# Eight-row attention and feed-forward block: query tiles for two pairs, one transpose for a batch's maxima, part of the rescaling on GpSimd

### Which function is being tuned?

```python
x = x + L0_xattn(layernorm(x), ctx, Wq, Wk, Wv, Wo)      # 32 query heads, 8 key/value heads of 16, softmax over keys
x = x + L0_ffn(layernorm(x), weight, bias, lora_A, lora_B, starts)
x = x + L1_xattn(layernorm(x), ctx, Wq, bq, Wk, bk, Wv, bv)   # 16 heads of 32
x = x + L1_ffn(layernorm(x), W_base, b_base, enc0, enc1, coefs0, coefs1, mask0, mask1)

# in L1_xattn, with Q, K, V of shape (8 * 16, 128, 32):
scores = einsum('bqd,bkd->bqk', Q, K) / sqrt(32)
attn = softmax(scores, axis=0)          # over all 128 (row, head) pairs, not over keys
res = einsum('bqk,bkd->bqd', attn, V)
```

### What was edited?

The tiles of split queries of the first attention hold four rows in place of two. The maxima of a row lie as 32 columns side by side, so that `MT` is one transpose of 128x32 in place of four of 128x8. TensorE runs four products on a preset tile before its list begins, no longer waits for the identity matrix ahead of everything, and the first key/value product waits for one chunk of weights at a time. Seven of the 16 `NM` steps go to GpSimd, for which VectorE writes the factors in SBUF as well (a product of 128x128 for each group). The lists of all engines and the banks are laid out anew; for instance the value products `V1` of rows 0 and 1 now stand ahead of `PV1` of rows 4 and 5, where they stood behind `F1` of row 7 (`V1.0`) and of row 5 (`V1.1`). Some waits name more steps, since the order of those steps changed. The diff is cut to the core.

```diff
--- before.py
+++ after.py
+WARM = 4
...
-LX.4 LC.0.0 LW.wkv.0 LX.1 LX.5 LW.wkv.1 LC.0.1 LX.0 LI LW.wq0.0 LW.wq0.1 LX.2 LC.0.2 LX.3 LW.wq0.2 LW.wq0.3 LS
...
+LW.wkv.0 LC.0.0 LX.0 LW.wkv.1 LC.0.1 LX.1 LI LW.wq0.0 LW.wq0.1 LX.2 LX.3 LC.0.2 LW.wq0.2 LW.wq0.3 LX.4 LS
...
-XT.0.1:0 V0.0:1 XT.0.0:3 V0.1:0 K0.0:1 Q0.0.0:2 Q0.0.1:0 MX.0.0:5 XT.0.3:2 MX.0.3:4 XT.0.2:3 V0.2:0 MX.0.1:5
...
-XT.2.6:3 SM.9:0 XT.2.7:2 K1.11:1 S1.10:5 Q1.13:0 Q1.12:3 S1.11:4 K1.12:1 SM.10:0 K1.13:3 K1.15:2 SM.11:0 S1.12:5
-Q1.14:3 K1.14:0 V1.6:1 S1.13:4 Q1.15:0 SM.12:0 V1.7:3 SM.13:0 S1.14:5 WM:0 S1.15:4 SM.14:0 WE.0:1 WE.1:2 SM.15:0
-V1.4:1 WE.2:3 WE.3:1 V1.2:3 V1.5:1 PV1.6:2 PV1.7:1 OX1.6:0 OX1.7:3 V1.3:2 PV1.4:1 OX1.4:1 XT.3.6:3 PV1.5:2
-F1.6:3 OX1.5:0 XT.3.7:2 PV1.2:1 PV1.3:0 F1.7:2 OX1.2:0 XT.3.4:1 V1.0:3 XT.3.5:2 OX1.3:1 F1.4:0 F1.5:1 V1.1:0
-XT.3.2:3 PV1.0:2 PV1.1:1 OX1.0:0 XT.3.3:3 OX1.1:2 F1.2:0 XT.3.0:3 F1.3:1 XT.3.1:3 F1.0:0 F1.1:1
...
+XT.0.0:3 V0.0:1 XT.0.1:2 V0.1:3 Q0.0.0:1 K0.0:3 Q0.0.1:2 XT.0.2:1 XT.0.3:0 V0.2:3 MX.0.1:5 MX.0.0:4 Q0.1.0:1
...
+S1.12:5 K1.14:2 S1.13:4 K1.15:3 SM.12:0 SM.13:0 WM:0 S1.14:5 S1.15:4 SM.14:0 WE.0:1 SM.15:0 V1.6:2 V1.7:1 V1.4:0
+WE.1:3 V1.5:2 WE.2:1 V1.2:3 PV1.6:2 PV1.7:0 V1.3:1 OX1.6:2 V1.0:3 OX1.7:1 WE.3:2 V1.1:0 PV1.4:2 PV1.5:1 OX1.4:0
+XT.3.6:2 OX1.5:3 PV1.2:1 PV1.3:0 XT.3.7:1 F1.6:2 OX1.2:0 F1.7:1 XT.3.4:3 PV1.0:2 OX1.3:0 PV1.1:1 OX1.0:2
+XT.3.5:0 F1.4:3 OX1.1:2 XT.3.2:0 F1.5:1 XT.3.3:0 F1.2:2 XT.3.0:0 F1.3:3 XT.3.1:0 F1.0:1 F1.1:3
 """
 
...
-SET.2 LNs.0.1 CL.0.0 LNs.0.5 LNs.0.0 XT.0.1 L.wq0.0 LNn.0.0 LNs.0.4 LNs.0.2 XT.0.0 C0 LNs.0.3 K0.0 L.wq0.2
...
-S1.15 WE.0 WE.1 FM.3 V1.4 WE.2 WE.3 FZ.3 FF.3 V1.2 NM.15 NM.12 NM.13 NM.14 V1.5 FF.2 NM.8 NM.11 OX1.6 NM.9 NM.10
-OX1.7 LNs.3.6 FF.1 LNs.3.7 V1.3 NM.5 XT.3.6 OX1.4 NM.4 NM.6 NM.7 OX1.5 XT.3.7 LNs.3.4 FF.0 F1.6 LNs.3.5 NM.0
...
+SET.2 L.wkv.0 LNs.0.0 SET.3 LNs.0.1 CL.0.0 LNn.0.0 L.wkv.1 LNs.0.2 XT.0.0 LNs.0.3 XT.0.1 L.wq0.2 C0 L.wq0.3
...
+FF.3 V1.4 V1.7 NM.14 WE.1 V1.5 NM.15 FF.2 WE.2 V1.2 NM.9 FF.1 CL.2.0 NM.7 NM.10 V1.3 OX1.6 NM.6 LNs.3.6 OX1.7
+WE.3 LNs.3.7 V1.0 V1.1 NM.5 OX1.4 FF.0 XT.3.6 LNs.3.4 L.wbase.3 XT.3.7 NM.3 OX1.5 F1.6 LNs.3.5 NM.2 OX1.2 F1.7
+XT.3.4 OX1.3 LNs.3.2 LNs.3.3 XT.3.5 OX1.0 LNn.3.3 OX1.1 F1.4 XT.3.2 LNs.3.0 XT.3.3 LNs.3.1 F1.5 LNn.3.1 XT.3.0
...
+ZP.14 ZP.15 CL.2.5 L.wbase.0 CL.2.2 NM.12 NM.13 CL.2.3 NM.8 NM.4 CL.2.1 NM.11 LNs.3.6 L.wbase.1 LNs.3.7
+L.wbase.2 XB.6 XB.7 NM.0 LNs.3.4 NM.1 LNs.3.5 LNs.3.2 LNs.3.3 XB.4 LNs.3.0 XB.5 LNs.3.1 XB.2 XB.3 XB.0 XB.1
 """
...
 KMS = numbered(POOL_ORDER, "KM")
-NMS = numbered(DVE_ORDER, "NM")
...
 
-            Q_h, Q_l = s1("Q_h", [2, REP, P], F32R), s1("Q_l", [2, REP, P], F32R)
-            mx = s1("mx", [2, REP, KVH])
-            negmax = s1("negmax", [2, D], F32R)
+            Q_h, Q_l = s1("Q_h", [4, REP, P], F32R), s1("Q_l", [4, REP, P], F32R)
+            mx = s1("mx", [2, KVH * REP])
...
+        nm_dve, nm_pool = sem("nm_dve"), sem("nm_pool")
         xb_ready = sem("xb_ready")
...
+
+        def scaled(eng, step):
+
+            if step in NMS:
+                eng.wait_ge(nm_dve, NMS[step] + 1)
+            else:
+                eng.wait_ge(nm_pool, NMS_POOL[step] + 1)
 
...
-                                         src[e * HALF:(e + 1) * HALF, b % 2, :, :].rearrange("p r q -> p (r q)").bitcast(F32)
+                                         src[e * HALF:(e + 1) * HALF, b % 4, :, :].rearrange("p r q -> p (r q)").bitcast(F32)
                                          ).then_inc(qs_loaded[b % 2], 16)
...
@@ -559,12 +567,16 @@
 
         @block.tensor
         def _(pe):
-            pe.wait_ge(ident_loaded, 16)
+            pe.wait_ge(v0_set, 2)
+            for _ in range(WARM):
+                pe.matmul(ps[:, 2 * NG - 1, :], V0[:, 0, 0:4, :].rearrange("p g d -> p (g d)"),
+                          V0[:, 0:2, :, :].rearrange("p b g d -> p (b g d)"), start=True, stop=True)
             for step in PE_ORDER:
                 kind = step[0]
                 if kind == "XT":
                     n = XN[step]
...
                     dst = take(pe, step)
-                    for k in range(2):
-                        chunk_split(pe, ("wkv", k))
                     ctx_split(pe, 0, b)
-                    last = project(pe, dst[:, 0:2 * P],
-                                   lambda c: (ctxT_h[:, c, b % 2, :], ctxT_l[:, c, b % 2, :]),
-                                   lambda c: (wkv_h[:, c, :], wkv_l[:, c, :]))
+                    for c in range(C):
+                        chunk_split(pe, ("wkv", c // 2))
+                        last = passes(pe, dst[:, 0:2 * P], (ctxT_h[:, c, b % 2, :], ctxT_l[:, c, b % 2, :]),
+                                      (wkv_h[:, c, :], wkv_l[:, c, :]), start=(c == 0), stop=(c == C - 1))
                     last.then_inc(psum_full, 1)
...
-                        last = pe.matmul(dst[:, k, :], Q_h[half, b % 2, r, :],
+                        last = pe.matmul(dst[:, k, :], Q_h[half, b % 4, r, :],
                                          KM_h[half, b % 2, :, :].rearrange("p g k -> p (g k)"),
...
-                    for r in range(REP):
-                        last = pe.transpose(dst[0:KVH, r * P:(r + 1) * P], mx[:, b % 2, r, :], ident[:, :])
-                    last.then_inc(psum_full, 1)
+                    pe.transpose(dst[0:KVH * REP, 0:P], mx[:, b % 2, :], ident[:, :]).then_inc(psum_full, 1)
                 elif kind == "ST":
...
-                        pe.wait_ge(nm_dve, NMS[("NM", b // 2 * C + c)] + 1)
+                        scaled(pe, ("NM", b // 2 * C + c))
...
-                    if p:
+                    if p >= 2:
 
                         for k in range(2):
-                            act.wait_ge(qs_loaded[k], 16 * 6 * p)
-                        all_filled(act, [("MX", b, r) for b in (2 * p - 2, 2 * p - 1) for r in (2 * half, 2 * half + 1)])
-                    act.activation(Q_h[:, :, 2 * half:2 * half + 2, :],
+                            act.wait_ge(qs_loaded[k], 16 * 6 * (p - 1))
+                        all_filled(act, [("MX", b, r) for b in (2 * p - 4, 2 * p - 3) for r in (2 * half, 2 * half + 1)])
+                    act.activation(Q_h[:, 2 * p % 4:2 * p % 4 + 2, 2 * half:2 * half + 2, :],
                                    place(step).rearrange("p (r b q) -> p b r q", r=2, b=2),
...
-                    act.activation(negmax[0:KVH, b % 2, :], place(step)[0:KVH, :], ACT.Copy,
+                    act.activation(negmax[0:KVH * REP, b % 2, :], place(step)[0:KVH * REP, 0:P], ACT.Copy,
...
-                    dve.tensor_tensor(fac(p), E[:, p, 1:1 + C, :], R[:, :].unsqueeze(1).broadcast_to([P, C, P]), ALU.mult).then_inc(fac_ready, 1)
+                    dve.tensor_tensor(fac(p), E[:, p, 1:1 + C, :], R[:, :].unsqueeze(1).broadcast_to([P, C, P]),
+                                      ALU.mult).then_inc(fac_ready, 1)
+                    for c in range(C):
+                        if ("NM", C * p + c) in NMS_POOL:
+                            dve.wait_ge(fac_ready, n + 1)
+                            dve.tensor_tensor(E[:, p, 1 + c, :], E[:, p, 1 + c, :], R[:, :],
+                                              ALU.mult).then_inc(fac_copied, 1)
                 elif kind == "NM":
...
+                elif kind == "NM":
+                    g = step[1]
+                    pool.wait_ge(fac_copied, sum(s[1] >= g // C * C for s in NMS_POOL))
+                    pool.tensor_tensor(P1[:, g, :, :], P1[:, g, :, :],
+                                       E[:, g // C, 1 + g % C, :].unsqueeze(1).broadcast_to([P, T, P]),
+                                       ALU.mult).then_inc(nm_pool, 1)
```

More of the change, by code:

```diff
@@ L46 @@
-QX.10 QX.11 LW.dft.0 QX.12 QX.13 LW.dft.1 LC.2.4 LW.dft.2 LW.dft.3 QX.14 QX.15 LC.2.5 LW.wbase.0 LW.wbase.1
-LW.wbase.2 LW.wbase.3 LC.2.2 LC.2.3 LB LC.2.0 LC.2.1 OUT.6 OUT.7 OUT.4 OUT.5 OUT.2 OUT.3 OUT.0 OUT.1
+LW.wkv.0 LC.0.0 LX.0 LW.wkv.1 LC.0.1 LX.1 LI LW.wq0.0 LW.wq0.1 LX.2 LX.3 LC.0.2 LW.wq0.2 LW.wq0.3 LX.4 LS
+LW.wo.0 LW.wo.1 LX.5 LW.wo.2 LW.wo.3 LC.0.3 LW.la.0 KL.0 LC.0.4 LX.6 LW.lb.0 LX.7 QL.0 LC.0.5 DM.0 LW.w0.0 QL.1
+LW.w0.1 DM.1 LC.0.6 LW.w0.2 LC.0.7 QL.2 KL.1 DM.2 QL.3 LW.w0.3 DM.3 LW.wk1.0 QL.4 LC.1.0 KL.2 LW.wk1.1 LC.1.1
@@ L48 @@
+LW.wk1.2 LW.wk1.3 DM.4 LW.wq1.0 QL.5 DM.5 LW.wq1.1 KL.3 LW.wq1.2 LC.1.2 QL.6 DM.6 QL.7 DM.7 LC.1.3 LW.wq1.3 QX.0
+QX.1 QX.2 LW.wv1.0 QX.3 QX.4 LC.1.4 LC.1.5 LW.wv1.1 QX.5 QX.6 LW.wv1.2 QX.7 LC.1.6 QX.8 LL LW.wv1.3 LC.1.7 QX.9
+QX.10 QX.11 QX.12 LW.dft.0 QX.13 LC.2.4 LW.dft.1 LC.2.5 LW.dft.2 QX.14 LW.dft.3 QX.15 LW.wbase.0 LC.2.2
+LW.wbase.1 LW.wbase.2 LC.2.3 LC.2.0 LC.2.1 LW.wbase.3 LB OUT.6 OUT.4 OUT.7 OUT.5 OUT.2 OUT.3 OUT.0 OUT.1
 """
 PE_TEXT = """
-XT.0.1:0 V0.0:1 XT.0.0:3 V0.1:0 K0.0:1 Q0.0.0:2 Q0.0.1:0 MX.0.0:5 XT.0.3:2 MX.0.3:4 XT.0.2:3 V0.2:0 MX.0.1:5
@@ L52 @@
[L52 to L61, removed]
@@ new lines @@
+MX.1.2:5 MX.0.2:4 V0.3:2 MX.0.3:5 Q0.1.1:0 MX.1.3:4 K0.1:2 MT.0:1 MX.1.1:5 XT.0.4:3 MX.1.0:4 XT.0.5:1 ST.0.0:5
```

(58 more changed lines are left out.)

67 lines of the change are left out of this document (19 added, 48 removed).

### What does the profiler show before the change?

How to read it: one execution, slowest core, us unless ns; L and a number is a source line. 1 busy time by engine, 2 the same in 40 slices (tenths; PEclk the granted TensorE clock), 3 DMA queues, 4 the chain that set the end, 5 groups by cost and what they waited for, 6 DMA issues and landing times.

```text
span 340.5 us, 6066 instructions
## 1 busy us (share of the span) xinstructions
PE 312.1 (92%) x2072; PEld 240.3 (71%) x2072; DVE 243.1 (71%) x364; ACT 163.0 (48%) x268; POOL 148.3 (44%) x195
## 2 busy tenths in 40 slices
...
GB/s 239 251 68 155 128 223 135 111 78 166 88 193 17 157 35 122 65 0 94 31 57 99 34 110 154 46 124 66 45 174 76 156 21 72 33 2 62 62 33 92
DMA packets 32239, 32.98 MB, mean 97 GB/s; under 512 B 4074, under 2 KB 21226, under 8 KB 32210
## 3 DMA queue, kind: packets, MB, share of 16 engines
...
## 4 chain that ended last, share of the span: by engine, by line
PE 81%; issue 6%; DVE 5%; POOL 5%; ACT 3%; POOLq 0%; ACTq 0%; DVEq 0%
PE ps L429 18%; PE ps L431 17%; PE ps L430 17%; PE ps L649 5%; PE ps L570 4%; PE ps L638 3%; PE ps L615 3%; PE ps L657 2%; PE ps L732 2%; PE ps L751 2%; POOL slot_l L1191 1%; DVE P L1141 1%; PE ps L625 1%; PE ps L666 1%; POOL rstd L1206 1%
## 5 line engine op out<-in xcount | busy, mean ns | idle before, releaser
L1049 DVE TENSOR_REDUCE mx<-ps 128x8 f32<-128x1024 f32 x32 | 38.5, 1219 | 16.5 <-PE ps L615 16.2
L1202 POOL TENSOR_SCALAR var_eps<-moments 128x1 f32<-128x1 f32 x32 | 8.2, 255 | 88.8 <-DVE moments L1012 87.9
L876 ACT ACTIVATE PT<-ps 128x1024 f32<-128x1024 f32 x32 | 32.1, 1025 | 10.6 <-PE ps L638 10.4
L429 PE MATMUL ps<-xT_h,slot_h 128*128 128x256 f32 x128 | 36.7, 287 | 0.2 <-POOL slot_l L1191 0.2
L431 PE MATMUL ps<-xT_h,slot_l 128*128 128x256 f32 x128 | 35.9, 280 | 0.0
L430 PE MATMUL ps<-xT_l,slot_h 128*128 128x256 f32 x128 | 35.9, 280 | 0.0
L1191 POOL TENSOR_TENSOR slot_l<-stg,slot_h 128x512 fp32r<-128x512 f32 x18 | 24.7, 1378 | 22.7 <-ACT slot_h L806 22.7
L570 PE MATMUL ps<-ident,xn 128*128 128x128 f32 x128 | 20.8, 290 | 13.6 <-ACT xn L818 11.8
L1195 POOL TENSOR_TENSOR ctxT_l<-ctx_in,ctxT_h 128x512 fp32r<-128x512 f32 x16 | 21.4, 1342 | 19.9 <-ACT ctxT_h L813 19.7
L570 PEld LDWEIGHTS ps<-ident,xn 128*128 128x128 f32 x128 | 15.6, 148 | 17.9 <-DMA ident<-in_eye 10.3
L429 PEld LDWEIGHTS ps<-xT_h,slot_h 128*128 128x128 f32 x128 | 24.1, 188 | 3.3 <-issue 2.2
...
## 6 DMA issues: line engine op xcount, KB each, us to landing
...
```

What stands on the lines that cost most here:

```text
L429: eng.matmul(dst, left[0], right[0], start=start, stop=False)
L876: act.activation(PT[:, g2, :], wide(step).rearrange("p k n -> p (k n)"), ACT.Exp, scale=SCALE0).then_inc(free(step), 1)
L1049: dve.tensor_reduce(mx[:, b % 2, r, :], wide(step).rearrange("p k (g t) -> p (k g) t", g=4), AX_X, ALU.max).then_inc(free(step), 1)
```

### How long did it take before?

| | |
|---|---|
| profiled execution | 342.74 us, span 340.5 us |
| PE (TensorE matmul) | 312.1 us busy, 92% of the span |
| DVE (VectorE) | 243.1 us, 71% |
| ACT (ScalarE) | 163.0 us, 48% |
| POOL (GpSimd) | 148.3 us, 44% |
| first step of TensorE starts at | 10.37 us |
| chain that ended last | PE 81%, issue 6%, DVE 5%, POOL 5%, ACT 3% |

### Did it help?

The kernel now needs 3.7% less time.

The changed kernel takes 330.44 us, the median of 4 runs, against 342.55 us before: a ratio of 0.9634, with a 95% interval of 0.9598 to 0.9671, so 12.1 us less. Ratios go by fast runs alone and leave out one of the four runs after the change (334.55 us) and one of the six of the experiment that took 338.11 us, while the medians count them. The profiled execution took 329.81 us, its span is 328.0 us where it was 340.5 us. The forecast was 330 us.

A forecast was written before the change was run, and what follows sets the result against it. TensorE was taken to bound the kernel, with gains from less work on it or from its idle time at the start and around the rescaling: 342.9 - 2.5 - 5 - 5 = 330.4 us, predicted 330 us, range 322 to 341.

The forecast's parts named there:

- Start, forecast 5 us: Start of the kernel: 2 us from quicker key/value products and 3 us from an earlier first query projection.
- First attention, forecast 2.5 us: Middle: 24 of 32 transposes of maxima fall away, 3.6 us by busy time, counted as 2.5 us since records overlap.
- Rescaling, forecast 5 us: Second attention's rescaling: VectorE freed and two value products moved earlier fill TensorE's 5.1 us idle time, counted as 5 us.
- 6 us of its work leave: Rescaling: seven multiplications of 1.2 us leave VectorE, seven small ones of perhaps 0.3 us come, about 6 us freed.
- two value products that had been moved earlier: Rescaling: two value products, moved earlier, fill part of TensorE's gap; no separate size given.
- The path to a slower end: GpSimd's 2.6 us multiplications delay second attention's last products, new order opens middle waits of 5 us or more: about 347 us; slower 0.09.

### Why was the prediction right, and where its steps were off?

The time was forecast as 330 us and came out at 330.44 us. It was reasoned that TensorE sets the pace, so that a gain must come from less work on it or from its idle time at the start and around the rescaling. That held. TensorE's idle time fell from 28.4 to 15.8 us, the span from 340.5 to 328.0 us. Its busy time reads 312.1 us before and 312.2 us after, but 5.5 us of the latter are products on a preset tile that do nothing for the result; the rest is 306.7 us. The main cause is that TensorE waits less near both ends of the kernel: 5.4 us were gained up to the first product that projects queries (the first query product) and 4.2 us behind the first maxima of the second attention's scores; 2.9 us came in between. The three forecasts of 5, 2.5 and 5 us lie close to these 5.4, 2.9 and 4.2 us, but each is made up otherwise than was reasoned, as told below, so a part of the agreement is luck.

**Start, forecast 5 us, 5.4 us by the trace.** It was forecast as 3 us from an earlier first query product and 2 us from quicker first products. The first row's transposes do not start earlier (10.58 us, 10.37 us before). What is earlier is the first key/value product (10.97 us in place of 12.19 us) and the second row's transposes (13.00 us in place of 16.84 us), and the 24 first key/value products go faster. With only the old order of the first transfers the kernel took 334.34 us, slower by 4.2 us (1.5 to 6.9), the first query product 3.5 us later. That order fits the new lists worse than the old ones: the first transposes began at 12.74 us there, as the new lists take row 0 first, and at 10.37 us in the kernel before, which took row 1 first. So this is not what the old order had cost before. Without the four products on a preset tile alone it took 332.76 us, slower by 2.8 us (1.2 to 4.5). The intervals hold the forecast 3 us and 2 us, and are wide.

The quicker products are told by the distance between starts of the same 128x256 product: 0.21 us (256 columns at 1.2 GHz) where TensorE had been idle from the start, 0.12 us (close to 2.4 GHz) where it had worked ahead. The Trainium skill, in "TensorE: Matmul & The Clock Gate", Part 1, says that the array runs at half its clock until it has been busy; the distances here agree. The granted clock stands at 1.00 in these two stretches, so it was the durations that showed the price. But working ahead did not keep the products quick in every execution. The traces of the five other kernels that keep the preset products have 3.4 us (6.8 us in one) at half the clock between 10 and 19 us, with products 0.21 us apart, behind 2.3 to 5.6 us of idleness; the changed kernel's own trace has none, behind 3.1 us. Two of these products (start, us, engine and line, out<-in), first with each transpose of maxima done four times (granted clock 0.50 from 12 to 14 us), then in the changed kernel (1.00):

```profile
12.16 0.41 PE L438 MATMUL ps<-wkv_l,ctxT_h 128*128 128x256 f32 x1
12.38 0.41 PE L439 MATMUL ps<-wkv_h,ctxT_l 128*128 128x256 f32 x1
```

```profile
11.86 0.28 PE L438 MATMUL ps<-wkv_l,ctxT_h 128*128 128x256 f32 x1
11.97 0.28 PE L439 MATMUL ps<-wkv_h,ctxT_l 128*128 128x256 f32 x1
```

With the new order of transfers the first query product came at 15.7 us in the changed kernel, at 15.9 to 16.6 us in those executions, and at 16.9 us without the preset products. So 1.2 us at that point is the best case of five, and where the rest of the timed 2.8 us comes from was not found.

**First attention, forecast 2.5 us, 2.9 us by the trace, and more than the term counted.** The term was 24 transposes. Doing each transpose four times over again made it 334.75 us, slower by 5.8 us (3.4 to 8.2), with a span longer by 2.9 us: the term's size was too small by the timed runs and about right by the trace. TensorE's idle time also fell between 30 and 80 us, from 3.4 to 2.0 us, which was given nothing. It was not full there before: in the slices from 43 to 51 us and from 60 to 77 us it was busy eight tenths, not nine. What the query tiles of four rows brought was not tried by itself. Against that stands a fall of the clock that was not foreseen. In the changed kernel TensorE waited 1.8 us ahead of the first transpose of maxima (line 636) and the granted clock then went to 1.2 GHz for 6.8 us. TensorE by stretch there (us, PE busy, granted clock, DMA share, GB/s):

```profile
30.00:34.00 4.00, 4.00 (x31) 1.00 1.08 234
34.00:36.00 2.00, 0.26 (x2) 1.00 1.03 153
36.00:38.00 2.00, 1.93 (x7) 0.58 0.42 100
38.00:40.00 2.00, 2.00 (x9) 0.50 0.42 74
```

About half of those 6.8 us is lost. What would have been gained without this is an estimate only: 2.9 + 3.4 = 6.3 us.

**Rescaling, forecast 5 us, 4.2 us by the trace, by another sum.** It was reasoned that VectorE is full here and 6 us of its work leave, so TensorE's idle time is filled. From the last maxima of the second attention to the end that idle time did fall, from 10.6 to 5.1 us, although 5.5 us more of value products stand there now. The time at half the clock fell there too, from 6.8 to 3.4 us, which is worth about 1.7 us. Before the change TensorE waited there for the multiplications on VectorE (line 1141; us in total, times, longest):

```profile
PE ps L751 <- DVE P L1141: 3.1, 3, 1.8
```

After the change no such wait is left. The gain shows only behind the first product with rescaled exponentials (56.6 us from there to the end before, 51.8 us after); from the first maxima up to it it is 111.3 us before and 111.9 us after. The split does pay: with all 16 multiplications back on VectorE it took 337.06 us, slower by 7.1 us (4.8 to 9.4), of which 3.6 us lie in this stage in the profiled execution. Two things were missed.

First, the order counts too. Two value products (2.73 us each) stand behind the last two shifts now, the products that take the running maximum off the last scores. With only these two put ahead of the shifts it took 338.11 us, slower by 7.5 us (5.8 to 9.3). They are work that needs none of the factors, and behind the shifts they run while the factors are made. The prediction counted two value products that had been moved earlier, and missed that these two had been moved later. What that move brought is not shown: before the change they stood ahead of the last scores, and the run that put them about there (345.16 us) added a wait on a PSUM bank that was not there before.

Second, VectorE and GpSimd hold each other up, in one place less and in another more, as follows.

Two of its instructions there took 1.31 and 1.78 us before the change; in the timeline before:

```profile
274.85 1.31 DVE L1117 TENSOR_TENSOR ZA<-R,E 128x128 f32<-128x128 f32 x1
276.09 1.78 DVE L1118 TENSOR_TENSOR ZA<-ZA,E 128x512 f32<-128x512 f32 x1
```

with GpSimd in the same time, splitting weights and context:

```profile
274.74 2.58 POOL L1191 TENSOR_TENSOR slot_l<-stg,slot_h 128x512 fp32r<-128x512 f32 x2
277.28 1.71 POOL L1195 TENSOR_TENSOR ctxT_l<-ctx_in,ctxT_h 128x512 fp32r<-128x512 f32 x1
```

After the change the new order leaves GpSimd idle from 263.0 to 263.6 us, and the chain passes mostly there:

```profile
263.08 0.29 DVE L1127 TENSOR_TENSOR ZA<-R,E 128x128 f32<-128x128 f32 x1 [1.22 <-POOL ZA L1257]
263.29 0.68 DVE L1128 TENSOR_TENSOR ZA<-ZA,E 128x512 f32<-128x512 f32 x1
```

That is 2.1 us on the path to the factors. But a later split on GpSimd (1.29 us from 266.33 us) now meets the product that makes the factors; this instruction before and after the change:

```profile
280.17 0.70 DVE L1137 TENSOR_TENSOR ps<-E,R 128x512 f32<-128x512 f32 x1
```

```profile
266.34 1.83 DVE L1147 TENSOR_TENSOR ps<-E,R 128x512 f32<-128x512 f32 x1
```

So 1.1 of the 2.1 us go back at once, and the factors of all four pairs take VectorE 5.9 us in place of 2.8 us. The prediction, which reckoned with 6 us less of VectorE's work, put this at nothing. When the two value products were put ahead of the shifts, GpSimd's splits fell beside the chain again, and the same instructions took 1.29 and 1.76 us. Both operands of all these lie in SBUF. The Trainium skill, in "GPSIMD Engine Reference", section 1, says that GpSimd shares its SBUF interfaces with VectorE and that VectorE's instructions with two SBUF inputs contend with it; the traces agree, with 1.78 against 0.68 us for 128x512. The multiplication by the factors keeps 1.21 us beside GpSimd at work: its factors are read from PSUM.

**What took gains back.** Moving 5.5 us of value products out of the second attention's score stage shortened it by only 2.6 us (93.5 to 90.9 us). There TensorE had no wait before and has 1.9 us now, and the chain that ended last runs through the transfers that spread the split queries. A wait that the value products used to cover may have come to light; it is 1.9 us of the 2.9 us that are missing, and this was not tried.

**The path to a slower end** was forecast as GpSimd's multiplications holding back the last products of the second attention, and new waits of 5 us or more in the full middle. These multiplications did take 2.44 us each, but no product of TensorE waits for one in the trace, and new waits in the middle stayed under 2 us each.

The five prices (2.8, 4.2, 5.8, 7.1 and 7.5 us) add to 27 us, over twice the 12.1 us gained. They do not add up since each undone part meets lists laid out for the changed kernel, and since executions differ in how long the clock was half. How the 12.1 us divide is known by stretch of the trace, not by part of the change.
